# Experts in four batches, merged steps of the second attention, masks by row halves and another order of the first loads in a two-layer network kernel

### Which function is being tuned?

```python
x = x + tanh(g_xattn[0]) * heads_attention(values=ctx, keys=ctx, query=layernorm(x))   # 16 x 16 scores for each token
x = x + tanh(g_ffn[0]) * low_rank_choice(layernorm(x))       # x @ W.T + weight of the best of 4 * (x @ Wd.T) @ Wu.T
x = x + tanh(g_xattn[1]) * cross_attention(layernorm(x), ctx, mask)      # 8 heads of 64, softmax over 128 keys
x = x + tanh(g_ffn[1]) * experts(layernorm(x))
...
def experts(x):                       # E = 8, K = 2, cap = 20
    probs = softmax(x @ Wr + br)
    topk_p, topk_e = top_k(probs, 2)
    buf = ...                         # tokens gathered by expert: (E, B * cap, C)
    h = relu(einsum('enc,ech->enh', buf, W1) + b1[:, None, :])
    y = einsum('enh,ehc->enc', h, W2) + b2[:, None, :]
    return ...                        # y of both experts, weighted by topk_p, where the place is below cap
```

### What was edited?

The experts run in four batches of eight samples (`e0` to `e3`, 160 columns each), the first three beside the last samples of the loop; the weights have three buffers instead of two and are loaded once a batch, four times in all. Each batch has its own combining stage (`c0` to `c3`). The second attention writes its two score banks and its two output banks side by side, so that one instruction takes the maxima of eight heads, one the reciprocals and one the scaling. The mask's matmul has 64 rows in each half of the array, where it had 128 twice. The selection `oh` is folded into `dw`, with a scaling `pds` on ScalarE before it. The second half of the products of the first three samples is made by VectorE. `biases` is loaded in two parts, the zero part of the bias of `ffn0` is left out, `pack_h` and `pack_b` are loaded behind the first transposed sample, and the mask is loaded twice. ScalarE adds the bias of the experts' outputs for batches 0 and 1. `ys` and `o_out` have memory of their own. Steps (`LAG`), banks and the order of pieces within a step are new on every engine.

```diff
-HB = B * CAP // 2
+HB = B * CAP // 4
+HELD = 24
+W_HELD = 3
...
-BIAS_AT, BIASES = layout([("qkv0", 3 * P), ("bo0", P), ("ffn0", P + PJ), ("br", E)])
+BIAS_AT, BIASES = layout([("qkv0", 3 * P), ("bo0", P), ("ffn0", PROJ + NG), ("br", E)])
...
+FIRST = {
+    "qkb": 3, "av2": 3, "av3": 3,
+}
...
@@ sync @@
-            sp.dma_start(mask8[:, :], a["mask"]).then_inc(d_mask, 16)
+            for row in (0, 64):
+                sp.dma_start(mask8[row:row + B, :], a["mask"]).then_inc(d_mask, 16)
...
+                if live(t, "e1w"):
+                    k = t - LAG["e1w"]
+                    done(sp, "e0y", k + 5)
+                    done(sp, "e1y", k - 3)
+                    n = 8 + k
+                    sp.dma_start(w1s[:, n % W_HELD, :], a["W1"][k]).then_inc(w_in[n % W_HELD], 16)
+                    sp.dma_start(w2s[:, n % W_HELD, :, :], a["W2"][k].rearrange("(c p) n -> p c n", p=P)).then_inc(w_in[n % W_HELD], 16)
...
@@ scalar @@
             act.dma_start(pack_a1[:, :], a["pack_a1"]).then_inc(d_a1, 16)
-            act.dma_start(bias32[:, :], a["biases"].partition_broadcast(P)).then_inc(d_bias, 16)
+            act.dma_start(bias32[:, 0:3 * P], a["biases"][0:3 * P].partition_broadcast(P)).then_inc(d_bias1, 16)
             act.dma_start(pack_a2[:, :], a["pack_a2"]).then_inc(d_a2, 16)
-            act.dma_start(pack_b[:, :], a["pack_b"]).then_inc(d_b, 16)
-            act.dma_start(pack_h[:, :], a["pack_h"]).then_inc(d_h, 16)
+            act.dma_start(bias32[:, 3 * P:], a["biases"][3 * P:].partition_broadcast(P)).then_inc(d_bias2, 16)
...
+                if live(t, "e0h0c"):
+                    k = t - LAG["e0h0c"]
+                    done(act, "e0h0", k)
+                    nc.scalar.activation(hT[:, k % 2, 0, :], PB["e0h0"][:, 0:HB], ACT.Relu, bias=b1s[:, k, 0:1]).then_inc(S["e0h0c"], 1)
+                if live(t, "e0yc"):
+                    k = t - LAG["e0yc"]
+                    done(act, "e0y", k)
+                    nc.scalar.activation(yT[:, 0:8, k, :], PB["e0y"][:, 0:HB].rearrange("p (b s) -> p b s", s=CAP), ACT.Identity, bias=b2c[:, k:k + 1]).then_inc(S["e0yc"], 1)
+                if live(t, "pds"):
+                    k = t - LAG["pds"]
+                    done(act, "rsB", k)
+                    nc.scalar.activation(pds[:, k % 2, :], PB["ffn0"][:, P + PROJ + NG:P + PJ], ACT.Copy, scale=rsB[:, k % 2, :]).then_inc(S["pds"], 1)
...
@@ tensor @@
                     for n in range(2):
-                        last = mm(PB[f"s1_{n}"][:, :], ident_b[:, k:k + 1].broadcast_to([P, P]), bc(mask_all[:, :], 1, 4), start=False, stop=True,
-                                  skip_group_check=True)
+                        r = slice(n * D1, (n + 1) * D1)
+                        last = mm(PB[f"s1_{n}"][:, :], ident_b[r, n * D1 + k:n * D1 + k + 1].broadcast_to([D1, P]), bc(mask_all[r, :], 1, 4),
+                                  start=False, stop=True, skip_group_check=True)
...
-                if live(t, "uh1"):
-                    k = t - LAG["uh1"]
-                    done(pe, "uyc", k - 1)
-                    mm(PB["uh1"][:, 0:HB], w1s[:, k % 2, 1 * P:2 * P], bufT[:, k, 0 * HB:1 * HB], start=True, stop=True).then_inc(S["uh1"], 1)
+                if live(t, "e0h1"):
+                    k = t - LAG["e0h1"]
+                    weights_here(pe, k)
+                    mm(PB["e0h1"][:, 0:HB], w1s[:, (E * 0 + k) % 3, 1 * P:2 * P], bufT[:, k, HB * 0:HB * 1], start=True, stop=True).then_inc(S["e0h1"], 1)
...
@@ vector @@
-                if live(t, "nmx1"):
-                    k = t - LAG["nmx1"]
+                if live(t, "nmx"):
+                    k = t - LAG["nmx"]
                     done(dve, "s1", k)
-                    nc.vector.tensor_reduce(nmx1[:, k % 2, 1, :], quarters(PB["s1_1"]), AXIS_X, ALU.max, negate=True).then_inc(S["nmx1"], 1)
-                if live(t, "nmx0"):
-                    k = t - LAG["nmx0"]
-                    nc.vector.tensor_reduce(nmx1[:, k % 2, 0, :], quarters(PB["s1_0"]), AXIS_X, ALU.max, negate=True).then_inc(S["nmx0"], 1)
+                    nc.vector.tensor_reduce(nmx1[:, k % 2, :], two_banks("s1").rearrange("p (h n) -> p h n", n=P), AXIS_X, ALU.max, negate=True).then_inc(S["nmx"], 1)
...
+                    nc.vector.reciprocal(rs1[:, :, :], pv_banks()[:, :, :, D1]).then_inc(S["rs1"], 1)
...
+                    tt(o1[:, :, :].rearrange("p (c n) d -> p n c d", n=2), pv_banks()[:, :, :, 0:D1], bc(rs1[:, :, :], 3, D1), ALU.mult).then_inc(S["o1"], 1)
...
-                    tt(dw[:, k % 2, :], oh15[:, :], PB["ffn0"][:, P + PROJ + NG:P + PJ], ALU.mult).then_inc(S["dw"], 1)
+                    done(dve, "pds", k)
+                    nc.vector.scalar_tensor_tensor(dw[:, k % 2, :], kk[:, :], km[:, 0:1], pds[:, k % 2, :], ALU.is_equal, ALU.mult).then_inc(S["dw"], 1)
...
+                if live(t, "qkd"):
+                    k = t - LAG["qkd"]
+                    done(dve, "qkvc", k)
+                    h = slice(H0 // 2, H0)
+                    pqk = prod_qk[:, :].rearrange("p (h g d) -> p h d g", h=H0, g=H0)[:, h, :, :]
+                    qv = bc(qkv[:, k % 2, 0:P].rearrange("p (h d) -> p h d", h=H0)[:, h, :], 3, H0)
+                    kv = bc(PB["qkv"][k % 2][:, P:2 * P].rearrange("p (d g) -> p d g", d=D0), 1, H0 // 2)
+                    tt(pqk, qv, kv, ALU.mult).then_inc(S["qkd"], 1)
...
```

More of the change, by code:

```diff
@@ new lines, in step @@
+                if live(t, "su_tanh"):
+                    act.wait_ge(d_gate, 32)
+                    nc.scalar.activation(tg[:, :], gates[:, :], ACT.Tanh).then_inc(S["su_tanh"], 1)
+                if live(t, "c2ys"):
+                    k = t - LAG["c2ys"]
+                    done(act, "c2t", k)
+                    done(act, "c2m", k - 2)
+                    nc.scalar.copy(ys[:, k % 2, :, :], quarters(PB["c2t"][k % 2])[0:HALF, :, :]).then_inc(S["c0ys"], 1)
+                if live(t, "p0"):
+                    k = t - LAG["p0"]
+                    done(act, "nmx", k)
+                    for c in range(4):
+                        last = nc.scalar.activation(p1[:, 0, c, :], PB["s1_0"][:, c * P:(c + 1) * P], ACT.Exp,
+                                                    bias=nmx1[:, k % 2, 0 + c:1 + c])
+                    last.then_inc(S["p0"], 1)
@@ new lines, in step @@
+                if live(t, "p1"):
+                    k = t - LAG["p1"]
+                    for c in range(4):
+                        last = nc.scalar.activation(p1[:, 1, c, :], PB["s1_1"][:, c * P:(c + 1) * P], ACT.Exp,
+                                                    bias=nmx1[:, k % 2, 4 + c:5 + c])
+                    last.then_inc(S["p1"], 1)
+                if live(t, "e2h1c"):
+                    k = t - LAG["e2h1c"]
+                    done(act, "e2h1", k)
+                    nc.scalar.activation(hT[:, k % 2, 1, :], PB["e2h1"][:, 0:HB], ACT.Relu, bias=b1s[:, k, 1:2]).then_inc(S["e0h1c"], 1)
@@ L613, in step @@
             def step(t):
+                if live(t, "c3t"):
+                    k = t - LAG["c3t"]
+                    if k == 0:
+                        done(pe, "e3yc", 7)
+                    done(pe, "c3ys", k - 2)
+                    for c in range(4):
+                        y = flat(yT[:, 8 + 2 * k + c // 2, :, :])
+                        last = nc.tensor.transpose(PB["c3t"][k % 2][0:HALF, c * P:(c + 1) * P], y[:, (c % 2) * HALF:(c % 2 + 1) * HALF], ident[:, :])
+                    last.then_inc(S["c0t"], 1)
+                if live(t, "e0h3"):
+                    k = t - LAG["e0h3"]
+                    done(pe, "e0h1c", k + 1)
+                    mm(PB["e0h3"][:, 0:HB], w1s[:, (E * 0 + k) % 3, 3 * P:4 * P], bufT[:, k, HB * 0:HB * 1], start=True, stop=True).then_inc(S["e0h3"], 1)
+                if live(t, "e3h3"):
+                    k = t - LAG["e3h3"]
+                    done(pe, "e2yc", k + 7)
+                    done(pe, "c1f", k - 2)
+                    mm(PB["e3h3"][:, 0:HB], w1s[:, (E * 3 + k) % 3, 3 * P:4 * P], bufT[:, k, HB * 0:HB * 1], start=True, stop=True).then_inc(S["e0h3"], 1)
+                if live(t, "c0t"):
+                    k = t - LAG["c0t"]
+                    done(pe, "e1h2c", k + 6)
+                    for c in range(4):
+                        y = flat(yT[:, 0 + 2 * k + c // 2, :, :])
+                        last = nc.tensor.transpose(PB["c0t"][k % 2][0:HALF, c * P:(c + 1) * P], y[:, (c % 2) * HALF:(c % 2 + 1) * HALF], ident[:, :])
+                    last.then_inc(S["c0t"], 1)
                 if live(t, "qkv"):
@@ L641, in step @@
+                if live(t, "e2y"):
+                    k = t - LAG["e2y"]
+                    done(pe, "e2h1c", k)
+                    done(pe, "e2yc", k - 1)
+                    for c in range(HC):
+                        last = mm(PB["e2y"][:, 0:HB], w2s[:, (16 + k) % W_HELD, c, :], hT[:, k % 2, c, :], start=(c == 0), stop=(c == HC - 1))
+                    last.then_inc(S["e0y"], 1)
                 if live(t, "s1"):
@@ L713, in step @@
```

(157 more changed lines are left out.)

1087 lines of the change are left out of this document (523 added, 564 removed), and 49 rows, old and new, of tables (BANK, CONTINUES, COUNT, LAG).

### What did one profiled run look like?

The page is one execution under the profiler, slowest core; times in us unless marked ns, Lnnn a source line. Parts: engine busy times, 40 slices in busy tenths (PEclk is TensorE's granted clock), DMA queues, the critical chain, the costliest instruction groups (busy, mean ns, idle before and its releaser), DMA issues.

```text
span 555.9 us, 10810 instructions
## 1 busy us (share of the span) xinstructions
PE 489.7 (88%) x3622; PEld 405.6 (73%) x3622; DVE 418.9 (75%) x1425; ACT 373.3 (67%) x1114; POOL 366.0 (66%) x458
## 2 busy tenths in 40 slices
PE   0425799899999999999999999999999999899897
PEld 0213678788888887888888888888888887567676
DVE  2477799999999999999999999999776644401123
ACT  1213487788878888888788888888777776444332
POOL 1696898888899889988998899888775211200000
PEclk9999799999999999999999999999999999999999
DMA  6300000000000000000000000020111111222313
GB/s 217 109 0 6 6 5 6 6 6 11 6 7 6 6 5 6 6 11 6 8 6 6 7 5 6 14 75 2 39 40 38 39 39 40 75 63 90 106 38 86
DMA packets 26391, 17.42 MB, mean 31 GB/s; under 512 B 3008, under 2 KB 23904, under 8 KB 26208
## 3 DMA queue, kind: packets, MB, share of 16 engines
q1 hardware_dynamic: 25616, 14.79, 9.3%
q10 hardware_dynamic: 720, 1.94, 0.9%
HBM read 14.63 MB, written 2.10 MB: 30 GB/s over the span
## 4 chain that ended last, share of the span: by engine, by line
PE 73%; POOL 8%; DVE 7%; ACT 4%; issue 3%; DMA 3%; SPq 1%; DVEq 0%; POOLq 0%
PE bank L649 6%; PE bank L848 5%; PE bank L757 5%; PE bank L814 5%; PE bank L681 4%; PE bank L712 4%; PE bank L610 4%; PE bank L781 4%; PE bank L825 4%; PE bank L791 4%; PE bank L652 3%; PE bank L719 3%; PE bank L831 2%; PE bank L735 2%; PE bank L621 2%
## 5 line engine op out<-in xcount | busy, mean ns | idle before, releaser
L417 POOL TENSOR_TENSOR prod_qk<-qkv 128x1024 f32<-128x1024 f32 x32 | 66.0, 2061 | 6.4 <-ACT qkv L441 6.4
L424 POOL TENSOR_TENSOR prod_qk<-qkv 128x1024 f32<-128x1024 f32 x32 | 66.8, 2086 | 0.0
L791 PE MATMUL bank<-pack_a,xn 128*128 128x128 f32 x128 | 21.9, 287 | 32.7 <-ACT xn L509 29.1
L400 POOL TENSOR_TENSOR prod_av<-e,qkv 128x512 f32<-128x512 f32 x32 | 35.5, 1110 | 19.9 <-DVE o L1037 16.9
L951 DVE TENSOR_REDUCE bank<-prod_qk 128x128 f32<-128x1024 f32 x32 | 38.9, 1215 | 7.7 <-POOL prod_qk L417 7.7
L791 PEld LDWEIGHTS bank<-pack_a,xn 128*128 128x128 f32 x128 | 14.1, 145 | 37.3 <-ACT xn L509 36.9
L342 POOL TENSOR_TENSOR rstd<-var,minus_half 128x4 f32<-128x4 f32 x38 | 38.7, 1018 | 3.0
L649 PEld LDWEIGHTS bank<-kT,qT 64*128 64x128 f32 x512 | 31.1, 187 | 12.3 <-ACT qT L589 11.4
L462 ACT ACTIVATE p<-bank,nmx 128x128 f32<-128x128 f32 x128 | 36.5, 368 | 5.1 <-DVE nmx L879 2.2
L975 DVE TENSOR_REDUCE bank<-prod_qk 128x128 f32<-128x1024 f32 x32 | 38.8, 1212 | 1.3 <-POOL prod_qk L424 1.3
L1037 DVE TENSOR_REDUCE o<-prod_av 128x64 f32<-128x1024 f32 x32 | 38.6, 1205 | 0.5 <-POOL prod_av L351 0.5
(11 more groups left out here) (195 smaller groups left out, 1613.4 us busy)
## 6 DMA issues: line engine op xcount, KB each, us to landing
w1s<-in_W SPq DMA_DIRECT2D x16, 256.0 KB, 2.7
w2s<-in_W SPq DMA_DIRECT2D x16, 256.0 KB, 3.1
ctx_ring<-in_ctxT SPq DMA_DIRECT2D x32, 64.0 KB, 1.8
out<-prod_av SPq DMA_DIRECT2D x16, 128.0 KB, 1.8
x_all<-in_x SPq DMA_DIRECT2D x4, 448.0 KB, 5.3
pack_b<-in_pack_b ACTq DMA_DIRECT2D x1, 1025.0 KB, 8.9
bufT<-in_biases ACTq DMA_DIRECT2D x1, 357.0 KB, 6.8
pack_a<-in_pack_a ACTq DMA_DIRECT2D x1, 279.5 KB, 2.8
```

The lines of the kernel that those rows point to most:

```text
L417: nc.gpsimd.tensor_tensor(pqk, qv, kv, ALU.mult).then_inc(S["qkb"], 1)
L424: nc.gpsimd.tensor_tensor(pqk, qv, kv, ALU.mult).then_inc(S["qka"], 1)
L791: last = nc.tensor.transpose(PB["ln"][:, n * P:(n + 1) * P], xn[:, k % 3, n, :], ident[:, :])
```

### How long did it take before?

| what | value |
|---|---|
| time, median of 3 runs | 558.88 us (556.99 to 559.31) |
| the profiled execution: time, span | 557.71 us, 555.9 us |
| granted TensorE clock, mean | 0.988 |
| busy TensorE / weight load | 489.7 us (88%) / 405.6 us (73%) |
| busy VectorE / ScalarE / GpSimd | 418.9 us (75%) / 373.3 us (67%) / 366.0 us (66%) |
| TensorE's share of the chain that ended last | 73% |

### What was expected?

The prediction took VectorE and TensorE to bind the steady part together, and latency the start and end. Its terms, 11 + 8 + 5 + 10 - 10, summed to 24 us less: 535 us, range 517 to 552.

### Faster or slower?

Faster: a run takes 2.8% less time than it did.

The changed kernel takes 542.5 us (median of 4 runs, 541.41 to 544.04), against 558.07 us for the kernel before on the same chip: a ratio of 0.9722, with a 95% interval of 0.9688 to 0.9757, which is 15.6 us less. The profiled execution took 544.04 us, with a span of 542.3 us, 13.6 less than before.

The account below looks back on a forecast made before the run.

Parts of the forecast that it names:

- the mask's: Loop: mask matmuls, 19.4 us in all, have half the rows and can overlap in pairs; 5 us less on the TensorE-bound half.
- the tail's: Behind the loop: only the last of four batches is left there, which hides waits of the tail; 10 us less.
- the start: First samples, bound by latency: products off GpSimd 6 us and the split of the late biases 5 us, together 11 us less.
- VectorE in the loop: Loop: four instructions a sample fewer save 0.70 us a sample; over about 16 samples without expert work, 8 us less.
- the smaller expert matmuls: Experts: twice as many matmuls at 160 columns, taken at 0.18 us each, make 512 cost about 10 us more than 256 did.
- The split of the late biases: Start: the split on the chain of waits shrinks from 330 to 187 columns and stands earlier; 5 us less.
- The products that VectorE took over: Start: three samples' second halves move from GpSimd to VectorE; with part of the value products, 6 us less.
- The other side that the prediction named: Small expert matmuls cost 0.22 us, about 30 us more; ScalarE's doubled activations delay the loop's second half by 10: 565 us.

### Why the time fell, and why by less than the sum said

The prediction forecast 535 us, within 517 to 552, and the kernel took 542.5. The direction was right; 24 us less were forecast and 15.6 came. Of the five terms the mask's came out at about its size, and so did the tail's, net, though in another way than forecast. Those of the start and of VectorE in the loop failed: 19 us were forecast for them, and the changed kernel leads by 2.1 us at sample 15. The 10 us that the smaller expert matmuls were to cost were not there. So the sum came within 8 us partly because errors of opposite sign met.

**The main cause.** Expert work moved from behind the loop into it. In the kernel before, an expert of 320 columns has 4.3 us of matmuls in the chain, and 3 of the 16 had their output products when sample 31's first attention began to sum up at 433.6 us; in the changed kernel an expert of 160 columns has 2.2 us, and 15 of the 32 had theirs at that point, 439.9 us. That is some 20 us of work. The output products up to that point, eight instructions for an expert, first in the kernel before and then in the changed one:

```profile
L719 PE MATMUL bank<-hT,w2s x24: 432/432/435, 393.2 to 426.0; 128*128 128x320 f32 x24
```

```profile
L1002 PE MATMUL psum<-hT,w2s x64: 299/299/397, 233.8 to 330.8; 128*128 128x160 f32 x64
L1011 PE MATMUL psum<-hT,w2s x56: 299/299/302, 355.9 to 437.8; 128*128 128x160 f32 x56
```

From that point to the end the changed kernel needs 102.4 us and the kernel before 122.3, 19.9 less; in the second half of the loop it loses 8.4 us. Two cuts price the places. Beside the loop expert work is cheap: with some 33 us of it taken away there, the changed kernel took 529.9 us in one run, so that it costs 12.6 us, or 0.38 for each. Behind the loop it is dear: with 17.3 us of matmuls taken away there, the kernel before went from 556.6 to 542.4 us, 14.3 less, or 0.83 for each. A part of that is TensorE's clock, which fell twice behind the loop in the kernel before (the granted clock is the number before the last two); in the run without these matmuls it is 1.00 in both stretches:

```profile
485.00:488.00 3.00, 2.45 (x9) 1.61 (x8) 0.16 (x1) 1.33 (x4) 0.12 (x1) 0.54 0.01 2
526.00:531.00 5.00, 5.00 (x16) 3.42 (x14) 0.77 (x3) 0.81 (x2) 0.00 (x0) 0.66 0.09 26
```

In the chain three pairs of matmuls from 486.52 us on took 2.75 us, which take 1.62 at the full clock, and the eight matmuls of the output product at 526.37 took 3.82, where the others behind the loop take 2.16 to 2.42. That makes about 2.8 us, an estimate from one execution, and leaves 11.5 us or 0.66 for each. The changed kernel has a clock of 1.00 behind the loop until 530 us, so that its gain holds these 2.8 us too.

A kernel changed back in this alone, with the batches moved behind the loop, was not tried: the two prices come from cuts in two kernels, and how much of the 15.6 us is due to the place alone is not measured. The one part measured by itself is the mask, 5.1 to 6.6 us.

Why the place is cheap can be read in the chain of the changed kernel (start us, us, what). A step without expert work:

```profile
155.90 2.01 PE psum L965 x16
157.91 0.02 issue
157.93 0.22 DVE rs L1072
158.15 0.02 issue
158.17 0.70 DVE o L1076
158.88 0.04 issue
158.92 0.66 PE psum L1021 x4
```

A step with it:

```profile
286.21 1.73 PE psum L965 x16
287.94 0.59 PE psum L977 x4
288.53 0.35 PE psum L982 x2
288.88 1.10 PE psum L1002 x8
289.98 0.27 PE psum L1007 x2
290.25 0.44 PE psum L1021 x4
```

In both steps TensorE's pieces follow each other in the order of the program. After the output matmuls of the second attention (L965) the transposes (L1021) need VectorE's reciprocal and scaling, and in the first step the chain waits 1.00 us for them. In the second, the layer norm's transposes (L977) and matmuls of an expert (L982, L1002, L1007) stand there, and the chain does not leave TensorE. A step grows only from 12.48 us to 13.5, the mean of the last 16 ((439.9 - 223.5) / 16), with 4 x 0.27 + 1.10 = 2.2 us of expert work in most of them. The kernel before had an expert of 4.3 us in each of its last three steps, and they took 15.6 us ((433.6 - 386.9) / 3) against 12.39.

**The mask, forecast at 5 us: about right.** With the mask's matmuls over 128 rows again the changed kernel took 547.6 us, 5.1 more by the medians and 6.6 by the ratios to the kernel before. The forecast counted only the steps full of work; the run shows that the others pay too. By the starts of the first attention's second summation the 11 steps without expert work grew by 1.9 us in all and the last 16 by 2.8, so that the size was met partly by luck. In the chain the pair of matmuls takes 0.54 us before and 0.22 after. The Trainium skill's page "TensorE: Matmul & The Clock Gate", section "Why this matters for your kernels", says that matmuls with few contraction rows run side by side when their operands lie in different row groups; the trace agrees, with 0.54 us turned into 0.22, and with two matmuls of 376 ns each within 0.38 us.

**The start, forecast at 11 us: 3.0 came.** The split of the late biases did leave the chain: the second sample follows the first by 10.8 us where it took 15.5, about the 5 us forecast for it. The products that VectorE took over, forecast at 6, won nothing. One half of 1024 takes it 1.98 us, as long as GpSimd's 2.07, and it then has its sums to do as well, so that VectorE is busy for 25.1 us of the first 40 (17.6 before), from 28.84 to 49.8 us the chain does not leave it, and the fourth sample follows the third by 14.0 us where it took 12.3. The first product also stands behind a setup piece that waits for a load:

```profile
14.96 5.81 DMA pack_b<-in_pack_b
...
20.79 0.15 DVE ln_gain L1152
...
21.21 1.88 DVE prod_qk L1189
```

That wait looks like the reason, but with the piece two steps later the kernel took 544.6 us, no less: the first sample came 1.9 us earlier and the fourth 1.0 later, as the chain went over to the next load and the piece itself, with 2.1 us of conversions, stood on it at its new place. What the wait costs by itself stays open. The step of the prediction that failed is that work taken off GpSimd in the first samples would come off the chain; it went onto VectorE, which then bound there.

**VectorE's four instructions in the loop, forecast at 0.70 us a step and 8 us in all: nothing.** Between 110 and 222 us, where the kernel before has no expert work and the changed one two or three pairs of its matmuls, the busy time of the changed kernel by stretch is this (PE, PEld, DVE, ACT, POOL):

```profile
110.00:222.00 112.00, 108.68 (x897) 90.50 (x896) 107.29 (x343) 94.81 (x298) 100.23 (x117) 1.00 0.07 21
```

The kernel before has VectorE at 108.57 us with 383 instructions. At 12.48 and 12.39 us a step that is 11.95 us of VectorE in each step, against 12.01: 40 instructions fewer in nine steps gave 0.06 us a step, and not 0.70. By their durations the forecast was near: maxima, reciprocals, scaling and selection took 692 + 681, 175 + 174, 411 + 405 and 292 + 171 ns, 3.00 us a sample, and now take 1221, 206, 692 and 228 ns, 2.35. But durations overlap (the two maxima started 0.60 us apart and lasted 0.69 and 0.68), and a conversion behind the scaling takes 0.51 us where it took 0.41.

The step that failed is that the loop's step follows VectorE's load: VectorE's time fell a little, and the step grew by 0.09 us. With the maxima in two instructions again it had 0.1 us a step more to do, and the kernel took 541.2 us with the same step; but the maxima stand just ahead of a place where VectorE waits 0.16 us for TensorE anyway. With the expert work of two batches taken away the chain shows what sets a step. It goes round through both engines, on VectorE from the residual sum to the scaling, and on TensorE from the transposes to the matmuls that the next residual sum needs:

```profile
264.53 0.29 DVE x_all L1167
...
270.49 0.70 DVE o L1074
...
271.24 0.66 PE psum L1019 x4
...
276.19 0.91 PE psum L849 x8
```

The next residual sum starts at 277.12, 12.59 us after the first. So work taken off VectorE can shorten a step only where it stands on this round. That is read from the chain, and no run took a part of the round away alone.

**Twice as many expert matmuls, forecast to cost 10 us: not there.** The forecast took busy time net of overlap. In the chain behind the loop the eight matmuls of an output product mostly take 2.16 us at 320 columns and 1.09 to 1.10 at 160, and a pair of the hidden layer 0.54 and 0.27: half. These matmuls' time goes by the columns, and a group's busy time divided by its count is not what one instruction costs in a row of them. The other side that the prediction named, with ScalarE's doubled relus holding up the loop, does not show either: the chain of the step with expert work shown above has no ScalarE in it.

**The tail, forecast at 10 us: 19.9 less the 8.4 lost in the loop, 11.5.** The size is about right, but not by the forecast's way, which was that only the last of four batches is left behind the loop and that this hides waits. At the last sample's dispatch, at 487.5 us, the third batch had output products for 3 of its 8 experts. And the tail still has waits. From the last sample's dispatch to the end it is 555.9 - 484.2 = 71.7 us before and 542.3 - 487.5 = 54.8 after. The weights are now loaded four times and each load serves half the columns, and the chain waits for them behind the loop:

```profile
493.02 3.52 DMA w2s<-in_W
...
511.85 4.63 DMA w2s<-in_W
...
519.57 3.57 DMA w2s<-in_W
```

These are 11.7 us on the chain of the last 50. A fourth weight buffer was not tried.

### What carries over to other kernels?

Where engines work in order, a step can have a place in which the binding engine waits for another; independent work of that engine put into that place, in program order, cost less than half its length here (0.38 us for each us), and at the end of the kernel most of it (0.83, or some 0.66 without what the clock gave back). So split a late stage as early as its inputs allow, and count what the split adds in loads. Price a term by what an instruction adds in a row of its kind, not by its duration and not by busy time: here four pairs of instructions merged into one each fell by 0.65 us in duration and by 0.06 in the engine's busy time, and matmuls of half the columns took half the time. And work taken off a busy engine shortens a step only where it stands on the chain.

### What did the runs show of the hardware?

A VectorE instruction can stand still beside a GpSimd product. The conversion of the mask's 32 x 128 bytes takes 0.2 us alone; in the run with the setup piece two steps later its second half took 1.98 us, from 36.72 to 38.70 us, while a GpSimd product ran from 36.54 to 38.62. In the kernel before, the bias split's conversion of 330 columns took 2.04 us beside such a product, and the same conversion of 384 columns, earlier, 0.36 us. The Trainium skill's page "SBUF — State Buffer", section "Summary: rules for kernel authors", says that in some modes of VectorE the second of the two to issue is blocked until the first is done; the trace agrees, with 38.70 against 38.62 us at the ends.

When TensorE's work behind the loop was thinned out by the whole second batch, its clock fell to a mean of 0.64 between 480 and 520 us, from 0.96 there in the kernel before, and the combining matmuls took twice as long: with some 33 us of matmuls taken away the time fell by 18.0 us.
